# Negated row maxima as rows of the stacked operands, in place of a product of their own

### Which function is being tuned?

```python
qh = q.reshape(b, NUM_HEADS, d, lq)          # b 8, heads 8, d 16, lq 256
s = SCALE * jnp.log(k_length.astype(jnp.float32))[:, None, None, None]
attn = jnp.einsum('bhdq,bhdk->bhqk', qh, kh)
attn = jax.nn.softmax(s * attn, axis=-1)
out = jnp.einsum('bhqk,bhdk->bhdq', attn, vh)
...
x = x + _L0_xcond_ref(_layernorm(x, axis=-1), ctx_2048, ctx_2048, itok_B_779_1933)
x = x + _L0_ffn_ref(_layernorm(x, axis=-1), w_router, w_fc, w_proj)
# _L0_ffn_ref: h = x w_fc (256 -> 1024, 2 experts), a = square(leaky(h)), a w_proj, times the router's weight
```

### Which lines change?

From batch 2 on, the transposed maxima (now 32 rows) are spread by one transfer over the fourth rows of `q_st`, after the last `scores_qk` of the batch, and the fourth rows of `k_st` hold the 0/1 pattern, laid there once for each buffer. From batch 4 on a transfer of zeros clears the fourth rows of `q_st` before the next `scores_qk` with that buffer. `scores_kq` then has four products in a call, and had eight. Batches 0 and 1 keep the product with `pick`. The order of calls is another on all engines.

```diff
+        pick_k = sb("pick_k", [2 * HD, PAIRS, KEYS], f32r)
+        zeros = sb("zeros", [2 * HD, DIM], f32r)
...
-        nm_r = two("nm_r", [P, KC, 2, HALF], f32r)
+        nm_r = two("nm_r", [P, KC, P], f32r)
...
+        def stack_pick(q, j):
+            q.wait_ge(s_picks, 2)
+            q.wait_ge(s_st, PAIRS * (j + 1))
+            q.dma_start(k_st[j][3:P:4, :, :].bitcast(f32), pick_k[:, :, :].bitcast(f32)).then_inc(s_pickst[j], 16)
+
+        def clear_max(q, b):
+            j = b % 2
+            q.wait_ge(s_zeros, 1)
+            wait(q, s_st, PAIRS * (b - 1))
+            q.dma_start(q_st[j][3:P:4, :, :].bitcast(f32),
+                        zeros[:, :].unsqueeze(1).to_broadcast([2 * HD, PAIRS, DIM]).bitcast(f32)).then_inc(s_clear[j], 16)
+
+        def stack_max(q, b):
+            j = b % 2
+            q.wait_ge(s_mrows, b + 1)
+            q.wait_ge(s_sn, PAIRS * b + PAIRS)
+            q.dma_start(q_st[j][3:P:4, :, :].bitcast(f32),
+                        mx[j][0:2 * HD, :].unsqueeze(1).to_broadcast([2 * HD, PAIRS, DIM]).bitcast(f32)).then_inc(s_mxst[j], 16)
...
             def max_rows(b):
                 act.wait_ge(s_mt, b + 1)
+                if b < 2:
+                    act.activation(mx[j][:, :], snp[:, 0, 0:DIM], ACT.Copy).then_inc(s_mrows, 1)
+                    return
                 wait(act, s_st, PAIRS * (b - 1))
-                act.activation(mx[j][:, :], snp[:, 0, 0:DIM], ACT.Copy).then_inc(s_mrows, 1)
+                wait(act, s_mxst[j], 16 * (b // 2 - 1))
+                act.activation(mx[j][0:2 * HD, :], snp[0:2 * HD, 0, 0:DIM], ACT.Copy).then_inc(s_mrows, 1)
...
             def scores_qk(b, g):
+                    if b >= 2:
+                        pe.wait_ge(s_pickst[j], 16)
+                    wait(pe, s_clear[j], 16 * (b // 2 - 1))
...
             def max_transpose(b):
+                cols = P if b < 2 else 2 * HD
                 for qc in range(KC):
-                    last = pe.transpose(snp[:, 0, qc * P:(qc + 1) * P],
-                                        nm_r[j][:, qc, :, :].rearrange("p e r -> p (e r)").bitcast(f32), ident)
+                    last = pe.transpose(snp[0:cols, 0, qc * P:(qc + 1) * P], nm_r[j][:, qc, 0:cols].bitcast(f32), ident)
...
             def scores_kq(b, g):
                 if g == 0:
-                    pe.wait_ge(s_mrows, b + 1)
+                    if b < 2:
+                        pe.wait_ge(s_mrows, b + 1)
...
+                    else:
+                        pe.wait_ge(s_mxst[j], 16 * (b // 2))
                 wait(pe, s_exp, PAIRS * b + g)
                 for kc in range(KC):
                     for e in range(2):
-                        pe.matmul(stp[:, e, kc * DIM:(kc + 1) * DIM], k_st[j][rows, g, kc * P:(kc + 1) * P], q_st[j][rows, g, :],
-                                  start=(kc == 0), stop=False, skip_group_check=True)
+                        last = pe.matmul(stp[:, e, kc * DIM:(kc + 1) * DIM], k_st[j][rows, g, kc * P:(kc + 1) * P],
+                                         q_st[j][rows, g, :], start=(kc == 0), stop=(b >= 2), skip_group_check=True)
+                    if b >= 2:
+                        continue
                     for e in range(2):
                         last = pe.matmul(stp[:, e, kc * DIM:(kc + 1) * DIM], pick[rows, g, :], mx[j][rows, :],
```

Of the new orders, SyncE's around the third batch (before, then after):

```diff
             load_weights(sp, 1, 0)
             load_weights(sp, 1, 1)
-            load_kv(sp, 4)
-            load_weights(sp, 1, 2)
-            load_v(2)
-            load_kv(sp, 5)
-            load_v(3)
-            load_weights(sp, 1, 3)
-            load_x(sp, 4)
             stack_k(sp, 2, 0)
+            stack_pick(sp, 0)
+            stack_k(sp, 2, 1)
             stack_q(sp, 2, 0)
-            stack_k(sp, 2, 1)
             stack_q(sp, 2, 1)
             stack_q(sp, 2, 2)
             stack_k(sp, 2, 2)
```

More of the change, by code:

```diff
@@ L191, in _ @@
             load_x(sp, 1)
+            load_v(0)
             load_consts()
+            load_v(1)
+            keep(0)
             stack_k(sp, 0, 0)
@@ L233, in _ @@
             stack_k(sp, 2, 2)
-            load_x(sp, 5)
+            load_x(sp, 6)
+            load_weights(sp, 1, 2)
+            load_v(3)
+            load_weights(sp, 1, 3)
+            keep(1)
             load_weights(sp, 1, 4)
[L236 to L239, removed]
             stack_q(sp, 3, 0)
+            stack_pick(sp, 1)
+            stack_q(sp, 3, 1)
             stack_k(sp, 3, 0)
             stack_k(sp, 3, 1)
-            stack_q(sp, 3, 1)
+            stack_k(sp, 3, 2)
             stack_q(sp, 3, 2)
-            stack_k(sp, 3, 2)
+            load_kv(sp, 4)
+            load_kv(sp, 5)
+            stack_max(sp, 2)
             load_v(4)
+            load_weights(sp, 1, 5)
+            load_x(sp, 7)
+            keep(2)
+            stack_k(sp, 4, 0)
+            stack_k(sp, 4, 1)
+            load_kv(sp, 6)
+            stack_q(sp, 4, 0)
+            stack_max(sp, 3)
+            stack_q(sp, 4, 1)
+            clear_max(sp, 4)
+            stack_k(sp, 4, 2)
             load_v(5)
+            stack_q(sp, 4, 2)
+            load_weights(sp, 1, 6)
+            stack_k(sp, 5, 0)
+            stack_q(sp, 5, 0)
             keep(3)
-            load_kv(sp, 6)
-            load_x(sp, 6)
-            load_x(sp, 7)
+            keep(4)
             load_kv(sp, 7)
[L253 to L261, removed]
             stack_k(sp, 5, 1)
-            stack_q(sp, 5, 0)
+            clear_max(sp, 5)
+            stack_k(sp, 5, 2)
             stack_q(sp, 5, 1)
-            stack_k(sp, 5, 2)
             stack_q(sp, 5, 2)
-            load_v(7)
-            keep(5)
+            stack_max(sp, 4)
+            load_weights(sp, 1, 7)
+            clear_max(sp, 6)
+            stack_k(sp, 6, 0)
             stack_q(sp, 6, 0)
-            stack_k(sp, 6, 0)
             stack_q(sp, 6, 1)
@@ L273, in _ @@
             stack_q(sp, 6, 2)
+            stack_max(sp, 5)
             stack_k(sp, 6, 2)
+            keep(5)
+            store(0)
+            load_v(6)
+            stack_q(sp, 7, 0)
+            keep(6)
             stack_k(sp, 7, 0)
+            stack_q(sp, 7, 1)
+            stack_max(sp, 6)
+            stack_q(sp, 7, 2)
             stack_k(sp, 7, 1)
-            stack_q(sp, 7, 0)
-            stack_q(sp, 7, 1)
+            load_v(7)
+            clear_max(sp, 7)
             stack_k(sp, 7, 2)
-            stack_q(sp, 7, 2)
-            store(0)
-            keep(6)
+            stack_max(sp, 7)
+            store(1)
             keep(7)
-            store(1)
             store(2)
@@ L364, in _ @@
             square(1, 3)
-            place_v(7)
             square(1, 4)
+            place_v(5)
+            place_v(6)
             square(1, 5)
@@ L502, in _ @@
+            max_rows(0)
             x_ln(3)
             x_rstd(3)
-            split_w(0, 3)
-            exp(1, 0)
+            q_part_hi(2)
+            exp(0, 0)
+            k_part_hi(2)
+            exp(0, 1)
+            q_part_hi(3)
+            x_ln(4)
+            x_rstd(4)
+            exp(0, 2)
             split_w(0, 4)
-            q_part_hi(3)
-            exp(1, 1)
+            exp(0, 3)
             split_w(0, 5)
             split_w(0, 6)
+            max_rows(1)
+            split_w(0, 7)
@@ L511, in _ @@
+            exp(1, 0)
+            split_w(1, 0)
+            exp(1, 1)
+            split_w(1, 1)
+            x_ln(5)
             exp(1, 2)
+            k_part_hi(3)
+            x_rstd(5)
+            exp(1, 3)
             y_ln(0)
+            max_rows(2)
             y_rstd(0)
[L514 to L517, removed]
+            x_ln(6)
+            k_part_hi(4)
             split_w(1, 2)
-            split_w(1, 3)
+            q_part_hi(4)
@@ L539, in _ @@
-            exp(2, 0)
-            q_part_hi(5)
+            exp(2, 0)
+            exp(2, 1)
+            k_part_hi(5)
+            xt_part_hi(0)
+            exp(2, 2)
+            exp(2, 3)
+            q_part_hi(5)
+            split_w(1, 3)
+            max_rows(3)
+            leaky(0, 0)
+            square_hi(0, 0)
+            split_w(1, 4)
+            leaky(0, 1)
+            square_hi(0, 1)
+            coef_exp(0)
+            exp(3, 0)
+            leaky(0, 2)
+            exp(3, 1)
@@ L557, in _ @@
             y_ln(2)
             y_rstd(2)
-            exp(3, 2)
-            exp(3, 3)
+            split_w(1, 6)
+            max_rows(4)
             square_hi(0, 4)
+            leaky(0, 5)
+            x_ln(7)
+            y_ln(3)
+            square_hi(0, 5)
+            y_rstd(3)
+            q_part_hi(6)
+            k_part_hi(7)
+            exp(4, 0)
+            x_rstd(7)
             leaky(0, 6)
[L563 to L566, removed]
+            square_hi(0, 6)
@@ L567, in _ @@
+            exp(4, 1)
+            xt_part_hi(1)
+            split_w(1, 7)
             leaky(0, 7)
[L568 to L571, removed]
             exp(4, 2)
-            xt_part_hi(1)
+            square_hi(0, 7)
```

(258 more changed lines are left out.)

496 lines of the change are left out of this document (188 added, 308 removed).

### Where does the old version spend its time?

One profiled execution on the slowest core, in us unless ns is written; L12 is line 12 of the kernel. 1 busy time (PEld: TensorE's weight loads), 2 busy tenths in 40 slices (PEclk: granted clock), 3 DMA queues, 4 the chain that ended last, 5 costly groups with the idle time before them and its releaser, 6 DMA issues.

```text
span 192.3 us, 3953 instructions
## 1 busy us (share of the span) xinstructions
PE 159.3 (83%) x1440; PEld 135.2 (70%) x1440; DVE 141.2 (73%) x313; ACT 97.6 (51%) x179; POOL 57.2 (30%) x66
## 2 busy tenths in 40 slices
PE   0044797533899997999999989999999999999991
PEld 0033554312787685787899869997986999999991
DVE  5688954998789999999999999984278774141421
ACT  3402657943478574297437336562647344344520
POOL 6302354731040622210532402420223223244420
PEclk9999999995599999999999999999999999999999
DMA  4466999973000240421300420000010000010001
GB/s 123 168 221 193 261 309 338 263 248 108 0 31 27 78 143 27 159 65 53 114 2 29 143 78 5 27 2 3 0 55 3 0 0 3 0 55 3 0 0 55
DMA packets 18498, 16.31 MB, mean 85 GB/s; under 512 B 1840, under 2 KB 18352, under 8 KB 18480
## 3 DMA queue, kind: packets, MB, share of 16 engines
q1 hardware_dynamic: 17616, 15.28, 25.5%
q10 hardware_dynamic: 864, 0.79, 1.3%
HBM read 8.72 MB, written 1.05 MB: 51 GB/s over the span
## 4 chain that ended last, share of the span: by engine, by line
PE 51%; DVE 26%; issue 7%; SPq 5%; ACT 5%; DMA 4%; DVEq 0%; ACTq 0%
PE ops L1236 19%; PE hp L1218 18%; DVE negm L723 7%; PE pv L1202 5%; PE stp L1182 4%; DVE a_lo L821 3%; PE snp L1158 3%; DVE wproj_lo L843 2%; DMA cst<-consts 2%; DMA wfc_raw<-w_fc_t 2%; PE stp L1186 2%; ACT probs L436 2%; SPq L137 1%; SPq L168 1%; DVE pvt L742 1%
## 5 line engine op out<-in xcount | busy, mean ns | idle before, releaser
L322 POOL TENSOR_TENSOR a_buf<-l_buf 128x512 f32<-128x512 f32 x32 | 34.7, 1085 | 88.4 <-ACT l_buf L444 65.0
L821 DVE TENSOR_TENSOR a_lo<-a_buf,a_hi 128x512 fp32r<-128x512 f32 x32 | 23.1, 726 | 22.5 <-POOL a_buf L322 22.2
L436 ACT ACTIVATE probs<-stp 128x1024 f32<-128x1024 f32 x32 | 32.8, 1024 | 13.2 <-PE stp L1186 12.3
L1218 PE MATMUL hp<-xt_hi,wfc_hi 128*128 128x256 f32 x128 | 38.6, 301 | 0.4 <-issue 0.4
L1218 PE MATMUL hp<-xt_lo,wfc_hi 128*128 128x256 f32 x128 | 36.5, 285 | 0.0
L1218 PE MATMUL hp<-xt_hi,wfc_lo 128*128 128x256 f32 x128 | 36.4, 285 | 0.0
L723 DVE TENSOR_REDUCE negm<-snp 128x4 f32<-128x1024 f32 x28 | 34.1, 1219 | 3.1 <-PE snp L1158 3.0
L444 ACT ACTIVATE l_buf<-hp 128x512 f32<-128x512 f32 x32 | 19.1, 597 | 33.4 <-PE hp L1218 33.0
L1158 PE MATMUL snp<-k_st,q_st 64*128 64x256 f32 x112 | 14.9, 349 | 20.3 <-DMA q_st<-q_lo 10.8
L1236 PE MATMUL ops<-wproj_hi,a_hi 128*128 128x256 f32 x128 | 27.3, 294 | 0.0
L1218 PEld LDWEIGHTS hp<-xt_hi,wfc_hi 128*128 128x128 f32 x128 | 24.8, 193 | 3.0 <-issue 1.7
(11 more groups left out here) (73 smaller groups left out, 220.9 us busy)
## 6 DMA issues: line engine op xcount, KB each, us to landing
k_st<-k_hi SPq DMA_DIRECT2D x16, 128.0 KB, 2.1
wfc_raw<-w_fc_t SPq DMA_DIRECT2D x8, 256.0 KB, 5.4
wproj_raw<-w_proj_t SPq DMA_DIRECT2D x8, 256.0 KB, 5.2
q_st<-q_hi SPq DMA_DIRECT2D x14, 128.0 KB, 2.3
x_raw<-x SPq DMA_DIRECT2D x8, 128.0 KB, 2.9
k_st<-k_lo SPq DMA_DIRECT2D x8, 128.0 KB, 2.1
q_st<-q_lo SPq DMA_DIRECT2D x8, 128.0 KB, 2.1
v_raw<-ctx_t SPq DMA_DIRECT2D x8, 128.0 KB, 2.5
```

Of the source, the lines that this page charges most:

```text
L322: pool.tensor_tensor(a_buf[d % 2][:, :, :], l_buf[d % 2][:, :, :], l_buf[d % 2][:, :, :], ALU.mult).then_inc(s_a, 1)
L436: act.activation(probs[g][:, :, :, :], stp[:, :, :].rearrange("p e (c n) -> p e c n", c=KC), ACT.Exp).then_inc(s_exp, 1)
L821: dve.tensor_tensor(a_lo[d % NA][:, :, :], a_buf[d % 2][:, :, :], a_hi[d % NA][:, :, :].bitcast(f32), ALU.subtract).then_inc(s_alo, 1)
L1218: last = pe.matmul(hp[:, d % 2, half], wfc[w][:, kc, c * P:(c + 1) * P], xt[:, kc, :], start=(c % 2 == 0 and kc == 0 and w == 0 and xt is ...
```

### How long did it take before?

| | before |
|---|---|
| median of 3 runs | 193.11 us (193.11 to 193.41) |
| profiled execution | 194.08 us, span 192.3 us |
| TensorE products / weight loads busy | 159.3 us (83%) / 135.2 us (70%) |
| VectorE busy | 141.2 us (73%) |
| ScalarE / GpSimd busy | 97.6 us (51%) / 57.2 us (30%) |
| chain that ended last | TensorE 51%, VectorE 26% |

### What was expected?

TensorE was taken as the limit, with VectorE limiting as well before 112 us. From 193.1 us, less 3.8 for products, plus 0.3 for transfers, less 1.3 for the order, came 188.3 us, range 184.5 to 193.0.

### Did it help?

The kernel now needs 4.0% less time.

| | before | after |
|---|---|---|
| median | 193.26 us (4 runs, 193.11 to 194.19) | 187.3 us (4 runs, 184.34 to 188.06) |
| ratio to before | | 0.9599, 95% interval 0.9468 to 0.9729 |
| profiled execution, span | 194.08 us, 192.3 us | 184.34 us, 182.2 us |

The kernel is faster, by 6.0 us in the medians. The ratio says 7.7 us (5.2 to 10.3 us by its interval), since it leaves out the executions that took over 1.5% longer than the fastest of the same kernel, two of the four here. The profiled one is that fastest, 2.7 us ahead of the next, so the 10.1 us between the two spans are more than the typical gain.

The account below looks back on a forecast made before the run.

Parts of the forecast that it names:

- The price of the removed products: In 24 calls of the second score form, each gives back two slots of 0.12 us; 5.8 us of TensorE in all.
- Where they count: About eight calls behind 112 us count fully, 1.9 us; sixteen earlier, 3.9 us, count half, 1.9 us; together 3.8 us.
- The transfers: One or two small added transfers per batch on nearly idle queues, mostly hidden by the order of calls; cost 0.3 us.
- The order's term: Early, loads of later weights and inputs stand behind the third batch's stacks, shortening a 10.8 us wait; 1.3 us gained.
- The feared loss: Early, the new order starves TensorE longer: another 5 us at clock 0.50, new transfers queued; about 195 us, slower 0.17.

### Why was the prediction right, and which of its steps were not?

The main cause of the outcome is twofold, and measured in parts: the order of calls alone, with all products kept, took the kernel from 194.45 to 190.34 us (ratio 0.9785, 0.9725 to 0.9846), 4.2 us, and the removal of 96 products in that order is worth the remaining 3.6 us by the ratios (0.9599 / 0.9785; 0.8 to 6.4 us with both intervals). The order does not need the removal; the removal by transfers needs the order. In the old order, leaving the products out with nothing in their place gave 2.7 us (ratio 0.9862), but the full mechanism with its transfers cost 8.6% (211.72 us).

Work of TensorE means here the number of its products times the distance between their starts, 0.118 us for a full product or a pair on two row halves.

- **Forecast and time.** 188.3 us was forecast, within 184.5 to 193.0; measured were 187.3 us, from 193.26. So 4.8 us of gain were forecast, and 6.0 us came by the medians, 7.7 by the ratio.
- **The price of the removed products: right, as far as the runs can tell.** The prediction took two slots of 0.12 us a call, 5.8 us in all, and not the mean duration of 299 ns, which would make 28.7 us for 96. Leaving them out gave 2.7 us in the old order and about 3.6 us in the new one; the spans of the two traces of the new order, with and without the products, are 4.8 us apart. All three stay below 5.8 us and far from 28.7 us. The Trainium skill, "TensorE: Matmul & The Clock Gate", section "Why this matters for your kernels", says that small products on distinct row groups run at the same time; the trace agrees, with four products in two slots.
- **Where they count: right in size, by a reason that the runs do not bear out.** The prediction let all of the work behind 112 us count and half of that before, because VectorE limits there too; that made 3.8 us, close to the 3.6 us of the ratios. The size is partly luck. Three to four of the sixteen calls that it put where VectorE limits ran before 64 us, where TensorE was short of work. And with 5.4 us of VectorE's work taken away in the old order the kernel took 194.73 us beside 194.58; this time alone settles nothing, as the zero fills that GpSimd got for it held one operation of VectorE for 5.03 us in place of 0.41 us before 64 us. But from 64 to 112 us VectorE was busy 4.8 us less and TensorE's time beside its work did not fall (17.7 us behind 64 us, 17.1 before). Halving the keys in each maximum, from 1.22 to 0.69 us a maximum, lowered it to 14.9 us, so TensorE's waits for single results of VectorE are the likelier limit; that run is no proof, as its ratio is uncertain (0.9809, interval 0.9446 to 1.0171) and it took 12.7 us off VectorE's total as well. In the old order the removal returned about half of its work (2.7 of 5.7 us). In the new order TensorE has no wait behind 64 us, and the spans fell by 4.8 of the 5.7 us; the intervals of the times are too wide to show that the removal is worth more there.
- **The transfers: 0.3 us was forecast, 0.8 us lies in the traces.** That is how much more of the span is no work of TensorE when the products are removed and the transfers put in, in the new order (54.5 to 55.4 us). Before 64 us it is 1.1 us more; there TensorE waited 2.8 us for stacks of q parts with the transfers and 0.2 us without them (leaving aside the wait at the start). Behind 64 us it is 0.2 us less. That the order hides them was right: 2.9 to 4.2 us passed from the issue of each to its use, and it landed after 2.7 to 2.9 us. In the old order, where TensorE waited for all six, they cost 20 us.
- **The order's term: wrong step, and too small.** 1.3 us was forecast from a shorter 10.8 us wait for a stack of q parts, read as that of the third batch. It is the wait of the very first product, which starts at 10.8 us, as the timeline of the kernel before has it; after the change it is 11.3 us:

```profile
10.84 0.80 PE L1158 MATMUL snp<-k_st,q_st 64*128 64x256 f32 x4 [10.84 <-DMA q_st<-q_lo]
```

  A single wait in a group's line has no time of day. The third batch's first product did start earlier, at 33.8 in place of 39.6 us, but TensorE's work done by 64 us rose only from 21.3 to 22.4 us. The order alone gave 4.2 us, and the trace of that kernel (span 187.0 for 192.3 us) shows where: 2.1 us more work done by 64 us, and 3.1 us less time beside TensorE's work behind it (17.1 to 14.0 us).
- **The feared loss** of another stretch at half clock came in part: after the change the granted clock was 0.59 to 0.73 on the mean in the stretches from 30 to 40 us and from 45 to 55 us. Up to 64 us it was 0.89 on the mean, and 0.92 before; worked out from these means, that is an estimated 3 to 4 us more at the lower level, where 5 us were feared. It did not decide: by 64 us more of TensorE's work was done than before.

The steps that missed did not offset each other. Products and transfers came to 3.5 us net in the forecast and 3.6 us by the ratios, and the order's 1.3 us was 4.2; the time stayed inside the range because the range was wide enough for it.

What stays open: which of the moved calls in the new order gives its part of the 4.2 us. Fewer changes between attention and feed-forward products is not the reason behind 64 us, as there are 57 before and 56 in the new order. VectorE comes sooner to the maxima there (0.1 us after the score products in place of 0.6 us), and its instructions are held up less beside GpSimd; how much of the 4.2 us either gives was not measured.

### What carries over to other kernels?

Price a removed product by the distance between starts of its neighbours, not by its mean duration, and then ask whether TensorE waits in that stretch: here 96 products with 5.7 us of work were worth 2.7 us in an order with waits and about 3.6 us in one without, two figures that the noise does not tell apart. A transfer in place of a product trades throughput for latency: here it landed 2.7 to 2.9 us after its issue, and nothing was lost where other work stood in between, so this mechanism needs an order that provides it (1.086 against 0.960). Before a long wait enters a sum, look up when it happens.

### What did the runs show of the hardware?

Some of VectorE's instructions took much longer while one of GpSimd ran. In the timeline of the kernel before:

```profile
92.10 1.04 POOL L322 TENSOR_TENSOR a_buf<-l_buf 128x512 f32<-128x512 f32 x1 [8.74 <-PE pv L1202]
...
92.27 0.89 DVE L814 SCALAR_TENSOR_TENSOR coef<-logit,wtop 128x2 f32<-128x2 f32 x1
```

An operation on two elements a lane, 0.15 us in the shortest of its four instances, took 0.89 us and ended 0.02 us after GpSimd's 128x512 product. Summed over all of VectorE's instructions, time above the median of the same kind was 13.7 us before and 6.9 us after, nearly all of it beside instructions of GpSimd; from 64 to 112 us it was 4.4 and 0.6 us. The Trainium skill, "SBUF — State Buffer", section "Who interferes with whom", describes this: the two engines share a pair of ports, which VectorE uses, among other cases, for a second input from SBUF, and whoever starts second waits for the whole instruction of the other. The trace agrees with it in the two rows above, where VectorE's operation has two inputs. An order of calls that keeps them apart is part of what the new order does; its share was not measured alone.
